# Row attention: a second fixed pair of score banks, the last weighted sum by tiles, tokens turned by groups, and both pairs' high parts cast by VectorE

## The chip, the cores and the metric

One core of one Trainium2 chip runs the whole two-layer block in one launch. The metric is the device time of that launch in microseconds; less is better.

## What is computed

The input is an image batch `x` of shape (2, 128, 48, 48): two images with 128 channels and 2304 tokens each. Layer 0 is a convolution and state-space block with a residual, layer 1 is attention and a mixture of experts on the 2304 tokens of each image. Only the attention of layer 1 is touched:

```python
qkv = x @ w_qkv                      # x: layer-normed tokens, 8 heads of 128
scores = einsum('bhid,bhjd->bhij', q, k) * d ** (-0.5)
A = softmax(scores, axis=-1)         # over 2304 keys
z = einsum('bhij,bhjd->bhid', A, v)
t = t + z @ w_out + b_out
```

## The kernel before

The kernel has four stages: a start, a scan with the first image's state space, the attention of the first image beside more scan work (keys in the partitions), and, from about 1782 to 2761 us, the attention of the second image in `rows_attention_phase`. The experts follow. The change lies in `rows_attention_phase` and in the bank plan `score_ring` ahead of it.

There, 8 heads of 2304 queries make `NF` = 48 query groups of 384; a group is three tiles of 128 queries, so there are `NU` = 144 tiles `n`, and `F, i = divmod(n, 3)`. Weights are folded so that a head's scores are `q` (one projection per group, `project`) against the tokens themselves, and the weighted sum is over the tokens too; `output` applies the folded value and output weights. All is computed at about float32 accuracy with float16 parts: each operand is split in a high and a low float16 part, and a product is three matmuls (high·high, high·low, low·high).

For a tile, `scores` writes five chunks of keys (`KEYS`: four of 512, the last of 256) into PSUM banks out of six (`SCORE_BANKS`), waiting for the exponentials that free them (`SCORE_NEEDS`). VectorE takes a maximum of each chunk (`chunk_max`) and the whole (`whole_max`, which gives the negated maximum as bias). ScalarE then runs the jobs of `JOBS`: a pair of chunks as one instruction of 1024, and three single chunks. For the pair it writes the float32 exponential only (L1701, into the ring `p32` of `PX` = 4 buffers), and VectorE casts it to the high part (`cast_p`, L1748). For the single chunks ScalarE writes the float16 high part itself (L1699) and then the float32 one. GpSimd subtracts the high part from the float32 values, job by job, and writes the low part (L1883). SyncE then issues two transposing DMAs for the tile, high part (L1529) and low part (L1531), into `pT_hi` and `pT_lo`, which hold two groups.

`weighted_sum` works on the group whose three tiles are all transposed: 18 key tiles of 54 matmuls, 128x128 weights (the tokens) against 384 query columns, in three parts spread over three tile loops, beginning in the loop of the third tile of the next group (`BEHIND` = 5). `take_z` copies it out, `output` and `add_output` finish the group.

The order of each engine's work is the order of the program. TensorE's loop n: first score chunk of n, then query projection (i = 0) or output (i = 2), six key tiles of the sum, score chunks 1 to 4. VectorE's loop n: maximum of chunk 0 of n, query copies (i = 0) or output work (i = 2), `cast_p(n - 1)`, copy of the sum (i = 1), maxima of chunks 1 to 4, whole maximum. In the loops of the first groups (`has_group`) layer-norm and router work of the other image lies in between.

Before the tiles, the tokens are layer-normed by groups of three key tiles (`NQ` = 6), split (`tok_hi` by ScalarE, `tok_lo` by GpSimd) and turned to `xT_hi`, `xT_lo` by four transposing DMAs, each a half of nine key tiles.

Of the kernel before, what the change touches and what calls it, by code (L numbers as in the profile page):

```python
# [13 lines left out]
P = 128  # L14
NB = 2
L = 48 * 48
NT = L // P
TT = NB * NT
W = 384
NC = L // W  # L20
# [14 lines left out]
NF = H * NC  # L35
KP = NT // 2
TC = W // P
# [3 lines left out]
BANK = 512  # L41
# [6 lines left out]
NQ = NT // TC  # L48
# [3 lines left out]
ROW_AT = 8  # L52
C_AT = 4
NK = (L + BANK - 1) // BANK
JOBS = [(1, 2), (4,), (0,), (3,)]
NJ = len(JOBS)
SBANKS = 6
NU = NF * TC
PH = 3
# [717 lines left out]

def score_ring():

    free = [(b, 0) for b in range(2, SBANKS)]  # L780
    banks, needs = [], []
    for n in range(NU):
        single = [free.pop(0) for _ in range(3)]
        pair = (n - 1) * NJ + 1 if n else 0
        at = [single[0], (0, pair), (1, pair), single[1], single[2]]
        banks += [b for b, _ in at]
        needs += [x for _, x in at]
        free += [(at[job[0]][0], n * NJ + e + 1) for e, job in enumerate(JOBS) if len(job) == 1]
    return banks, needs


# [622 lines left out]
def rows_attention_phase(nc, m, s):  # L1414
# [74 lines left out]
    def three(k):  # L1489
        return slice(TC * k, TC * k + TC)  # L1490
# [16 lines left out]
    with nc.Block() as block:  # L1507
        @block.sync
        def _(sp):
            def turn_tokens(to, of, j):  # L1510

                nine = slice(NT // 2 * j, NT // 2 * (j + 1))
                return sp.dma_start_transpose(
                    to[:, L // 2 * j:L // 2 * (j + 1)].rearrange("p (r t) -> p r t", r=NT // 2),
                    of[:, nine, :].rearrange("p r c -> p (r c)"))

            for j in range(2):
                sp.wait_ge(hi_in, NC // 2 * (j + 1))
                turn_tokens(xT_hi, tok_hi, j).then_inc(turned[j], 16)
                sp.wait_ge(tok_in, NC * (j + 1))  # L1520
                turn_tokens(xT_lo, tok_lo, j).then_inc(turned[j], 16)
            for n in range(NU):
                F, i = divmod(n, TC)
                at = slice(i * P, (i + 1) * P)
                if i == 0 and F >= 2:
                    sp.wait_ge(pv_done, F - 1)
                sp.wait_ge(cast_in, n + 1)
                sp.wait_ge(exp_hi, (NJ - 1) * (n + 1))
                sp.dma_start_transpose(pT_hi[:, F % 2, :, at], p_hi[:, n % PH, :]).then_inc(pT_hi_in[i], 16)  # L1529
                sp.wait_ge(lo_in, NJ * n + NJ)  # L1530
                sp.dma_start_transpose(pT_lo[:, F % 2, :, at], p_lo[n % PH]).then_inc(pT_lo_in[i], 16)  # L1531
            for i in range(TC):
                sp.wait_ge(pT_hi_in[i], 16 * NF)
                sp.wait_ge(pT_lo_in[i], 16 * NF)

        @block.tensor
        def _(pe):
            def project(F):

                if 0 <= F - 3 < NQ:  # L1540
                    pe.wait_ge(lg_in, F - 2)
                elif F >= 4:
                    pe.wait_ge(o_in, F - 3)
                elif F:
                    pe.wait_ge(ql_in, F)
                if F < NC:
                    pe.wait_ge(turned[F // TC], 32)
                w = slice((F // NC) * P, (F // NC + 1) * P)
                o = misc[:, 0:W]
                nc.tensor.matmul(o, m_hi[:, w], xT_hi[:, cols(F)], start=True, stop=False)  # L1550
                nc.tensor.matmul(o, m_hi[:, w], xT_lo[:, cols(F)], start=False, stop=False)
                nc.tensor.matmul(o, m_lo[:, w], xT_hi[:, cols(F)], start=False, stop=True).then_inc(q_ps, 1)
# [33 lines left out]
            def scores(n, c):  # L1586

                F, i = divmod(n, TC)
                k = NK * n + c
                lo, hi = KEYS[c]  # L1590
                if i == 0 and c == 0:
                    pe.wait_ge(ql_in, F + 1)
                if k == 0:
                    pe.wait_ge(t_in, NQ)
                if k == 2:
                    pe.wait_ge(turned[1], 32)
                if SCORE_NEEDS[k]:
                    pe.wait_ge(exp_in, SCORE_NEEDS[k])
                o = sps[:, SCORE_BANKS[k], 0:hi - lo]
                qh, ql = q_hi[:, F % 2, i * P:(i + 1) * P], q_lo[:, F % 2, i * P:(i + 1) * P]  # L1600
                nc.tensor.matmul(o, qh, xT_hi[:, lo:hi], start=True, stop=False)
                nc.tensor.matmul(o, qh, xT_lo[:, lo:hi], start=False, stop=False)
                nc.tensor.matmul(o, ql, xT_hi[:, lo:hi], start=False, stop=True).then_inc(s_ready, 1)  # L1603

            def weighted_sum(n, first, last):

                F, part = divmod(n - BEHIND, TC)
                if not 0 <= F < NF:
                    return
                if part == 0 and first == 0:  # L1610
                    for i in range(TC):
                        pe.wait_ge(pT_hi_in[i], 16 * (F + 1))
                        pe.wait_ge(pT_lo_in[i], 16 * (F + 1))
                    if F:
                        pe.wait_ge(z_in, F)
                    else:
                        pe.wait_ge(tok_in, 2 * NQ)
                for kt in range(NT // TC * part + first, NT // TC * part + last):
                    hi, lo, o = pT_hi[:, F % 2, kt, :], pT_lo[:, F % 2, kt, :], pvps[:, 0:W]
                    nc.tensor.matmul(o, tok_hi[:, kt, :], hi, start=kt == 0, stop=False)  # L1620
                    nc.tensor.matmul(o, tok_hi[:, kt, :], lo, start=False, stop=False)  # L1621
                    mm = nc.tensor.matmul(o, tok_lo[:, kt, :], hi, start=False, stop=kt == NT - 1)  # L1622
                    if kt == NT - 1:
                        mm.then_inc(pv_done, 1)
# [35 lines left out]
        def _(act):  # L1660
# [19 lines left out]
            for n in range(NU):  # L1680
                T, i = divmod(n, TC)
                if n == 24:
                    act.wait_ge(route.less_top, 1)
                    nc.scalar.activation(route.ex, route.ex, ACT.Exp).then_inc(route.exp, 1)
                act.wait_ge(mneg_in, n + 1)
                if n >= PH:
                    act.wait_ge(pT_hi_in[i], 16 * T)
                for e, job in enumerate(JOBS):
                    k = NJ * n + e
                    lo, hi, bank = KEYS[job[0]][0], KEYS[job[-1]][1], SCORE_BANKS[NK * n + job[0]]  # L1690
                    to_hi, to_32 = p_hi[:, n % PH, lo:hi], p32[:, k % PX, 0:hi - lo]
                    if len(job) == 2:
                        src = sps[:, bank:bank + 2, :].rearrange("p a c -> p (a c)")
                    else:
                        src = sps[:, bank, 0:hi - lo]
                    if k >= PX:
                        act.wait_ge(lo_in, k - PX + 1)
                    if e:
                        nc.scalar.activation(to_hi, src, ACT.Exp, scale=head(T),  # L1699
                                             bias=mneg[:, n % 2:n % 2 + 1]).then_inc(exp_hi, 1)  # L1700
                    nc.scalar.activation(to_32, src, ACT.Exp, scale=head(T),  # L1701
                                         bias=mneg[:, n % 2:n % 2 + 1]).then_inc(exp_in, 1)

        @block.vector
        def _(v):
# [34 lines left out]

            def cast_p(n):

                k = NJ * n
                v.wait_ge(exp_in, k + 1)
                if n >= PH:
                    v.wait_ge(pT_hi_in[n % TC], 16 * (n // TC))
                    v.wait_ge(lo_in, NJ * (n - PH + 1))
                nc.vector.tensor_copy(p_hi[:, n % PH, BANK:3 * BANK], p32[:, k % PX, :]).then_inc(cast_in, 1)  # L1748

            def add_output(F):  # L1750

# [113 lines left out]
        def _(pool):  # L1865
# [7 lines left out]
            for n in range(NU):  # L1873
                T, i = divmod(n, TC)
                for e, job in enumerate(JOBS):
                    lo, hi = KEYS[job[0]][0], KEYS[job[-1]][1]
                    k = NJ * n + e
                    if e == 0 and n >= PH:
                        pool.wait_ge(pT_lo_in[i], 16 * T)
                    if e == 0:  # L1880
                        pool.wait_ge(cast_in, n + 1)
                    pool.wait_ge(exp_in, k + 1)
                    nc.gpsimd.tensor_tensor(p_lo[n % PH][:, lo:hi], p32[:, k % PX, 0:hi - lo], p_hi[:, n % PH, lo:hi],  # L1883
                                            ALU.subtract).then_inc(lo_in, 1)
# [338 lines left out]
```

## Time and profile before

| | |
|---|---|
| Median of three runs | 2841.61 us (2838.0 to 2844.6) |
| The profiled execution | 2845.75 us, span 2844.0 us |
| TensorE clock granted, mean | 0.976 of 2.4 GHz |
| Row attention | about 1782 to 2761 us of the span |
| Its steady part | one query group in 19.07 us |
| ScalarE, float32 exponential of 512, in the stage | 796 ns |
| VectorE, cast of 1024, in the stage | 702 ns |
| GpSimd, subtraction of 1024 / 512 / 256 | 2129 / 1157 / 673 ns |

The profile is one execution. A row of the timeline is an instruction, or several alike in a row; the idle time of the engine ahead of it and what ended it stand in brackets. Ends of matmuls are modelled; their starts are the better clock. The time of the execution is 1.75 us more than the span.

### The profile page before, as it was taken

What the parts mean: (1) busy time and instruction counts of PE and PEld (TensorE: products, weight loads), DVE (VectorE), ACT (ScalarE), POOL (GpSimd) and SP (SyncE); (2) the same over time, 40 slices, a digit from 0 to 9 for tenths busy, and PEclk for the clock granted to TensorE, in tenths of its full rate; (3) what the DMA queues carried; (4) which work ended last, traced back from release to release, by engine and by line L of the source; (5) the groups of instructions that cost most, each with busy time, mean ns of one, the idle gap of its engine ahead of it and who ended that gap; (6) DMA issues with size and microseconds to landing.
All of it is one profiled execution on the core that took longest, in us unless ns stands there. A gap on an engine that the chain in (4) does not pass through costs nothing. (4 is left out here: it accounts for less than half of the span.)

```text
span 2844.0 us, 46817 instructions
## 1 busy us (share of the span) xinstructions
PE 2616.4 (92%) x14560; PEld 1391.7 (49%) x14560; DVE 2399.8 (84%) x4580; ACT 2165.4 (76%) x4261; POOL 2337.8 (82%) x1948
## 2 busy tenths in 40 slices
PE   4777888779999999999999999799999999999989
PEld 2222222345555555555555555455555555555544
DVE  7999999978989999999999997688777777777756
ACT  7455454459999999999999998677777777777746
POOL 2799999849999999999999899577777777777747
PEclk8999999989999999999999999899999999999999
DMA  3666656335555555555555553599999999999960
GB/s 149 179 172 182 159 154 161 123 96 133 134 129 133 130 130 134 128 133 134 134 131 133 128 133 90 98 174 172 187 185 186 185 186 186 187 185 184 187 118 34
DMA packets 745402, 419.13 MB, mean 147 GB/s; under 512 B 689857, under 2 KB 701121, under 8 KB 744002
## 3 DMA queue, kind: packets, MB, share of 16 engines
q1 hardware_dynamic: 745154, 416.15, 68.0%
q8 instruction: 116, 1.90, 0.3%
q14 instruction: 132, 1.08, 0.1%
HBM read 239.12 MB, written 5.90 MB: 86 GB/s over the span
## 5 line engine op out<-in xcount | busy, mean ns | idle before, releaser
L1410 POOL TENSOR_TENSOR p_lo<-p,p_hi 128x768 f16<-128x768 f32 x432 | 711.8, 1648 | 95.6 <-ACT p L1227 95.4
L1701 ACT ACTIVATE p_rows<-s_ps,max_neg,escale 128x1024 f32<-128x1024 f32 (+1 forms) x576 | 483.7, 840 | 244.9 <-DVE max_neg L1723 242.3
L1883 POOL TENSOR_TENSOR u<-p_rows,xt 128x512 f16<-128x512 f32 (+2 forms) x384 | 478.9, 1279 | 130.2 <-DVE xt L1748 130.2
L1226 ACT ACTIVATE p_hi<-s_ps,escale 128x384 f16<-128x384 f32 x864 | 513.6, 594 | 65.5 <-PE s_ps L1008 53.9
L1713 DVE TENSOR_REDUCE max_parts<-s_ps 128x1 f32<-128x512 f32 (+1 forms) x720 | 431.1, 634 | 143.3 <-PE s_ps L1603 139.2
L1298 DVE TENSOR_REDUCE max_parts<-max_ps 128x1 f32<-128x384 f32 x864 | 468.3, 547 | 95.0 <-PE max_ps L1022 77.6
L1227 ACT ACTIVATE p<-s_ps,escale 128x384 f32<-128x384 f32 x864 | 513.4, 594 | 0.0
L1392 POOL TENSOR_TENSOR ch<-h,xt 128x384 f32<-128x384 f32 x384 | 385.1, 1003 | 4.5 <-issue 4.4
L711 POOL TENSOR_TENSOR ch<-h,c_sb 128x512 f32<-128x512 f32 (+1 forms) x320 | 363.1, 1164 | 10.6 <-DVE h L684 6.6
L1253 DVE TENSOR_TENSOR_SCAN h<-da,state,dbx 128x384 f32<-128x384 f32 x320 | 321.1, 1004 | 5.8 <-ACT da L1135 3.8
L1883 POOL TENSOR_TENSOR ur<-p_rows,xt 128x1024 f16<-128x1024 f32 x192 | 240.0, 1282 | 88.7 <-DVE xt L1748 88.1
L1699 ACT ACTIVATE xt<-s_ps,max_neg,escale 128x512 f16<-128x512 f32 (+1 forms) x432 | 307.2, 711 | 0.0
L1022 PE MATMUL max_ps<-xT_hi,q_hi 128*128 128x384 f16 x864 | 284.6, 330 | 17.0 <-DVE max_parts L1298 11.6
L572 PE MATMUL delta_ps<-delta,pick 128*128 128x512 f32 (+1 forms) x640 | 295.7, 593 | 2.9 <-ACT da L643 2.8
L1620 PE MATMUL pv_ps<-pT_hi,tok_hi 128*128 128x384 f16 x864 | 282.8, 327 | 12.9 <-DMA pT_lo<-ur 12.6
L1006 PE MATMUL s_ps<-q_hi,xT_hi 128*128 128x384 f16 x864 | 283.2, 328 | 1.6 <-ACT p L1227 1.5
L1040 PE MATMUL pv_ps<-p_hi,tok_hi 128*128 128x384 f16 x864 | 282.2, 327 | 2.6 <-POOL p_lo L1410 0.2
L1621 PE MATMUL pv_ps<-pT_lo,tok_hi 128*128 128x384 f16 x864 | 283.0, 328 | 0.0
L1622 PE MATMUL pv_ps<-pT_hi,tok_lo 128*128 128x384 f16 x864 | 282.9, 327 | 0.0
L1007 PE MATMUL s_ps<-q_lo,xT_hi 128*128 128x384 f16 x864 | 282.1, 326 | 0.0
L1008 PE MATMUL s_ps<-q_hi,xT_lo 128*128 128x384 f16 x864 | 282.0, 326 | 0.0
L1042 PE MATMUL pv_ps<-p_hi,tok_lo 128*128 128x384 f16 x864 | 281.7, 326 | 0.0
(291 smaller groups left out, 5362.2 us busy)
## 6 DMA issues: line engine op xcount, KB each, us to landing
rows<-rows_dram SPq DMA_DIRECT2D x384, 384.0 KB, 5.1
dx_rows<-rows_dram SPq DMA_DIRECT2D x256, 256.0 KB, 4.2
dx_rows<-rows_dram SPq DMA_DIRECT2D x64, 128.0 KB, 3.0
pick<-in_pick SPq DMA_DIRECT2D x4, 1024.0 KB
xin<-in_xin SPq DMA_DIRECT2D x2, 1152.0 KB, 6.2
xres<-in_xin SPq DMA_DIRECT2D x2, 1152.0 KB, 6.8
pT_hi<-xt SPq DMA_TRANSPOSE x144, 4.8
out<-out_sb SPq DMA_DIRECT2D x8, 256.0 KB, 2.0
```

Source lines behind the costliest of these rows:

```text
L572: nc.tensor.matmul(ring[:, n % 2, 0:hi - lo], s["pick"][:, d, :], delta[:, 0, lo:hi], start=True, stop=True).then_inc(d_ps, 1)
L711: nc.gpsimd.tensor_tensor(prod[:, n % NPROD, 0:hi - lo], hh[:, n % NH, 0:hi - lo], csb[:, lo:hi], ALU.mult).then_inc(prod_in, 1)
L1226: nc.scalar.activation(p_hi[:, n % PR, j, :], src, ACT.Exp, scale=sc).then_inc(exp_hi, 1)
L1227: nc.scalar.activation(p32[:, n % PR, j, :], src, ACT.Exp, scale=sc).then_inc(exp_in, 1)
L1253: nc.vector.tensor_tensor_scan(hh[:, n % HR, :], da[:, n % 3, :], dbx[:, 0:W], state[:, d:d + 1] if c else 0.0, ALU.mult, ALU.add).then_in ...
L1298: nc.vector.tensor_reduce(mxp[:, M % 2, i, c:c + 1], mps[:, n % 2, 0:W], AX.X, ALU.max).then_inc(mx_part, 1)
L1392: nc.gpsimd.tensor_tensor(prod[:, n % HR, :], hh[:, n % HR, :], csb[:, c * W:(c + 1) * W], ALU.mult).then_inc(prod_in, 1)
L1410: nc.gpsimd.tensor_tensor(p_lo[:, n % PR], p32[:, n % PR], p_hi[:, n % PR], ALU.subtract).then_inc(lo_in, 1)
L1699: nc.scalar.activation(to_hi, src, ACT.Exp, scale=head(T), bias=mneg[:, n % 2:n % 2 + 1]).then_inc(exp_hi, 1)
L1701: nc.scalar.activation(to_32, src, ACT.Exp, scale=head(T), bias=mneg[:, n % 2:n % 2 + 1]).then_inc(exp_in, 1)
L1713: nc.vector.tensor_reduce(mxp[:, n % 2, c:c + 1], sps[:, SCORE_BANKS[k], 0:hi - lo], AX.X, ALU.max).then_inc(mx_part, 1)
L1883: nc.gpsimd.tensor_tensor(p_lo[n % PH][:, lo:hi], p32[:, k % PX, 0:hi - lo], p_hi[:, n % PH, lo:hi], ALU.subtract).then_inc(lo_in, 1)
```

## The change

Score banks: chunks 1 and 2 keep banks 0 and 1; chunks 3 and 4 become a second pair in banks 2 and 3; chunk 0 alternates between banks 4 and 5. `JOBS` becomes three jobs: 1024, 768 and 512 columns. ScalarE writes a high part for the single job only; VectorE casts both pairs, with a semaphore count for each, and GpSimd waits for each cast. The high part's transpose waits for two casts and one ScalarE high part instead of one and three.

Tokens: six pairs of transposes, one for each group of three key tiles, with a wait that keeps at most two groups in flight; the query projection and the score chunks wait only for the groups that they read (`turned_to`).

Last sum: for the last group, `last_sum(i)` sums each tile of 128 query columns by itself over all 18 key tiles, as soon as that tile's transposes have landed, in place of the three parts over 384 columns.

```diff
-JOBS = [(1, 2), (4,), (0,), (3,)]
+JOBS = [(1, 2), (3, 4), (0,)]
...
 def score_ring():
-    free = [(b, 0) for b in range(2, SBANKS)]
     banks, needs = [], []
     for n in range(NU):
-        single = [free.pop(0) for _ in range(3)]
-        pair = (n - 1) * NJ + 1 if n else 0
-        at = [single[0], (0, pair), (1, pair), single[1], single[2]]
-        banks += [b for b, _ in at]
-        needs += [x for _, x in at]
-        free += [(at[job[0]][0], n * NJ + e + 1) for e, job in enumerate(JOBS) if len(job) == 1]
+        first, second = ((n - 1) * NJ + 1, (n - 1) * NJ + 2) if n else (0, 0)
+        alone = (n - 2) * NJ + 3 if n >= 2 else 0
+        banks += [4 + n % 2, 0, 1, 2, 3]
+        needs += [alone, first, first, second, second]
     return banks, needs
...
-            for j in range(2):
-                sp.wait_ge(hi_in, NC // 2 * (j + 1))
-                turn_tokens(xT_hi, tok_hi, j).then_inc(turned[j], 16)
-                sp.wait_ge(tok_in, NC * (j + 1))
-                turn_tokens(xT_lo, tok_lo, j).then_inc(turned[j], 16)
+            for j in range(NQ):
+                if j >= 2:
+                    sp.wait_ge(turned[j % 2], 32 * (j // 2))
+                sp.wait_ge(hi_in, j + 1)
+                turn_tokens(xT_hi, tok_hi, j).then_inc(turned[j % 2], 16)
+                sp.wait_ge(tok_in, 2 * (j + 1))
+                turn_tokens(xT_lo, tok_lo, j).then_inc(turned[j % 2], 16)
...
-                sp.wait_ge(cast_in, n + 1)
-                sp.wait_ge(exp_hi, (NJ - 1) * (n + 1))
+                sp.wait_ge(cast_in, 2 * (n + 1))
+                sp.wait_ge(exp_hi, n + 1)
...
+            def turned_to(j):
+                for g in range(max(j - 1, 0), j + 1):
+                    pe.wait_ge(turned[g % 2], 32 * (g // 2 + 1))
...
+            def last_sum(i):
+                pe.wait_ge(pT_hi_in[i], 16 * NF)
+                pe.wait_ge(pT_lo_in[i], 16 * NF)
+                if i == 0:
+                    pe.wait_ge(z_in, NF - 1)
+                at, F = slice(i * P, (i + 1) * P), NF - 1
+                for kt in range(NT):
+                    hi, lo, o = pT_hi[:, F % 2, kt, at], pT_lo[:, F % 2, kt, at], pvps[:, at]
+                    nc.tensor.matmul(o, tok_hi[:, kt, :], hi, start=kt == 0, stop=False)
+                    nc.tensor.matmul(o, tok_hi[:, kt, :], lo, start=False, stop=False)
+                    mm = nc.tensor.matmul(o, tok_lo[:, kt, :], hi, start=False, stop=kt == NT - 1)
+                if i == TC - 1:
+                    mm.then_inc(pv_done, 1)
...
-                    if e:
+                    if len(job) == 1:
                         nc.scalar.activation(to_hi, src, ACT.Exp, scale=head(T),
                                              bias=mneg[:, n % 2:n % 2 + 1]).then_inc(exp_hi, 1)
...
             def cast_p(n):
-                k = NJ * n
-                v.wait_ge(exp_in, k + 1)
                 if n >= PH:
                     v.wait_ge(pT_hi_in[n % TC], 16 * (n // TC))
                     v.wait_ge(lo_in, NJ * (n - PH + 1))
-                nc.vector.tensor_copy(p_hi[:, n % PH, BANK:3 * BANK], p32[:, k % PX, :]).then_inc(cast_in, 1)
+                for e in range(2):
+                    lo, hi = KEYS[JOBS[e][0]][0], KEYS[JOBS[e][-1]][1]
+                    k = NJ * n + e
+                    v.wait_ge(exp_in, k + 1)
+                    nc.vector.tensor_copy(p_hi[:, n % PH, lo:hi], p32[:, k % PX, 0:hi - lo]).then_inc(cast_in, 1)
...
-                    if e == 0:
-                        pool.wait_ge(cast_in, n + 1)
+                    if e < 2:
+                        pool.wait_ge(cast_in, 2 * n + e + 1)
```

## Rows read from the trace of the kernel before

**Rows 1.** The page, busy time of each engine and its share of the span:

```profile
PE 2616.4 (92%) x14560; PEld 1391.7 (49%) x14560; DVE 2399.8 (84%) x4580; ACT 2165.4 (76%) x4261; POOL 2337.8 (82%) x1948
```

**Rows 2.** Waits of TensorE, 1900 to 2700: waiter, releaser: total us, times, longest:

```profile
PE s_ps L1601 <- ACT p_rows L1701: 10.5, 40, 0.9
PE pv_ps L1620 <- DMA pT_lo<-ur: 3.0, 6, 1.4
```

**Rows 3.** Timeline of TensorE, one query group: start, us, instruction, [idle before]:

```profile
2306.02 0.39 PE L1601 MATMUL s_ps<-xT_hi,q_hi 128*128 128x512 f16 x1 [0.21 <-ACT p_rows L1701]
...
2307.43 0.32 PE L1620 MATMUL pv_ps<-pT_hi,tok_hi 128*128 128x384 f16 x1
...
2310.35 0.38 PE L1601 MATMUL s_ps<-xT_hi,q_hi 128*128 128x512 f16 x1
...
2326.50 0.33 PE L1620 MATMUL pv_ps<-pT_hi,tok_hi 128*128 128x384 f16 x1
```

**Rows 4.** Timelines of the other engines, from the maxima to the transpose of tile c:

```profile
2311.20 2.32 DVE L1713 TENSOR_REDUCE max_parts<-s_ps 128x1 f32<-128x512 f32 x4 [1.97 <-PE s_ps L1603]
...
2315.53 0.69 DVE L1748 CAST xt<-p_rows 128x1024 f16<-128x1024 f32 x1
...
2314.00 1.20 ACT L1701 ACTIVATE p_rows<-s_ps,max_neg,escale 128x1024 f32<-128x1024 f32 x1 [2.18 <-DVE max_neg L1723]
...
2316.35 4.99 POOL L1883 TENSOR_TENSOR ur<-p_rows,xt 128x1024 f16<-128x1024 f32 x4 [2.00 <-DVE xt L1748]
...
2321.37 2.47 SPq L1531 DMA_TRANSPOSE pT_lo<-ur  x1
```

**Rows 5.** Timelines of ScalarE, VectorE and GpSimd at the first tile, a:

```profile
2301.18 1.20 ACT L1701 ACTIVATE p_rows<-s_ps,max_neg,escale 128x1024 f32<-128x1024 f32 x1 [1.53 <-DVE max_neg L1723]
2302.28 0.56 ACT L1699 ACTIVATE xt<-s_ps,max_neg,escale 128x256 f16<-128x256 f32 x1
...
2302.41 0.69 DVE L1748 CAST xt<-p_rows 128x1024 f16<-128x1024 f32 x1 [0.67 <-ACT p_rows L1701]
...
2303.24 4.99 POOL L1883 TENSOR_TENSOR u<-p_rows,xt 128x1024 f16<-128x1024 f32 x4 [1.06 <-DVE xt L1748]
```

**Rows 6.** Timelines of VectorE and GpSimd where two of their operations meet:

```profile
1816.87 1.16 POOL L1883 TENSOR_TENSOR u<-p_rows,xt 128x512 f16<-128x512 f32 x1
...
1817.29 1.28 DVE L1748 CAST xt<-p_rows 128x1024 f16<-128x1024 f32 x1
...
1955.21 2.13 POOL L1883 TENSOR_TENSOR u<-p_rows,xt 128x1024 f16<-128x1024 f32 x1 [1.06 <-DVE xt L1748]
...
1955.32 2.18 DVE L758 TENSOR_TENSOR router_exp<-lg,top 128x144 f32<-128x144 f32 x1
...
1963.33 0.30 DVE L745 TENSOR_TENSOR cand<-cand,order 128x144 f32<-128x144 f32 x1
...
1963.55 2.12 POOL L1883 TENSOR_TENSOR u<-p_rows,xt 128x1024 f16<-128x1024 f32 x1 [3.23 <-DVE xt L1748]
```

**Rows 7.** The page, a costly group: columns are busy, mean ns | idle before:

```profile
L1410 POOL TENSOR_TENSOR p_lo<-p,p_hi 128x768 f16<-128x768 f32 x432 | 711.8, 1648 | 95.6 <-ACT p L1227 95.4
```

**Rows 8.** Timelines of ScalarE and the DMA queue at the stage's first tiles:

```profile
1810.97 1.20 ACT L1701 ACTIVATE p_rows<-s_ps,max_neg,escale 128x1024 f32<-128x1024 f32 x1 [6.77 <-DVE max_neg L1723]
...
1821.18 1.21 ACT L1701 ACTIVATE p_rows<-s_ps,max_neg,escale 128x1024 f32<-128x1024 f32 x1 [0.46 <-DVE max_neg L1723]
...
1830.39 2.73 SPq L1531 DMA_TRANSPOSE pT_lo<-ur  x1
```

**Rows 9.** Timelines: three 128-column matmuls, then the end of the last sum:

```profile
1701.38 0.33 PE L979 MATMUL misc_ps<-ident,max_neg 128*128 128x128 f16 x3
...
2741.92 2.50 SPq L1531 DMA_TRANSPOSE pT_lo<-ur  x1
...
2746.79 0.48 PE L1620 MATMUL pv_ps<-pT_hi,tok_hi 128*128 128x384 f16 x1 [5.66 <-DMA pT_lo<-ur]
...
2757.52 0.56 DVE L1739 COPY xres<-pv_ps 128x384 f32<-128x384 f32 x1 [14.20 <-PE pv_ps L1622]
```

More of the change, by code:

```diff
@@ L1510, in turn_tokens @@
             def turn_tokens(to, of, j):
-                nine = slice(NT // 2 * j, NT // 2 * (j + 1))
                 return sp.dma_start_transpose(
-                    to[:, L // 2 * j:L // 2 * (j + 1)].rearrange("p (r t) -> p r t", r=NT // 2),
-                    of[:, nine, :].rearrange("p r c -> p (r c)"))
-            for j in range(2):
-                sp.wait_ge(hi_in, NC // 2 * (j + 1))
-                turn_tokens(xT_hi, tok_hi, j).then_inc(turned[j], 16)
-                sp.wait_ge(tok_in, NC * (j + 1))
-                turn_tokens(xT_lo, tok_lo, j).then_inc(turned[j], 16)
+                    to[:, j * W:(j + 1) * W].rearrange("p (r t) -> p r t", r=TC),
+                    of[:, three(j), :].rearrange("p r c -> p (r c)"))
+            for j in range(NQ):
[5 more added lines that the diff above has]
+                turn_tokens(xT_lo, tok_lo, j).then_inc(turned[j % 2], 16)
             for n in range(NU):
@@ L1546, in project @@
                 if F < NC:
-                    pe.wait_ge(turned[F // TC], 32)
+                    turned_to(F)
                 w = slice((F // NC) * P, (F // NC + 1) * P)
@@ L1594, in scores @@
                     pe.wait_ge(t_in, NQ)
-                if k == 2:
-                    pe.wait_ge(turned[1], 32)
+                if k < NK:
+                    turned_to((hi - 1) // W)
                 if SCORE_NEEDS[k]:
@@ L1608, in weighted_sum @@
                 if not 0 <= F < NF:
+                    return
+                if F == NF - 1:
+                    if first == 0:
+                        last_sum(part)
                     return
@@ L1692, in _ @@
                     if len(job) == 2:
-                        src = sps[:, bank:bank + 2, :].rearrange("p a c -> p (a c)")
+                        src = sps[:, bank:bank + 2, :].rearrange("p a c -> p (a c)")[:, 0:hi - lo]
                     else:
```

## Prediction

> **What bounds the kernel now.** I read the busy shares of the page first: in the third stage, row attention, which is the only one touched, three engines are near their limits, so a share alone decides nothing [rows 1]. Then the table of who waited for whom in the steady part of that stage: TensorE waited only 13.5 us of 800, 10.5 us of it before the first score chunk of a tile, for ScalarE to release a score bank, and 3.0 us for a landed low-part transpose [rows 2]. So TensorE is almost the bound, and the rest is a question of which loop closes last. For that I took one query group (three tiles; a, b, c) out of the timeline and call P the start of the weighted sum in the loop of tile c, 2307.43; the next P is 2326.50, one group is 19.07 us [rows 3]. TensorE's own share of it: 18 matmuls of 384 columns take 2.92 us, 0.4225 ns a column; 20736 columns of sums, 20736 of scores and 1152 of queries are 18.0, and the outputs 0.76 (1.41 from 2306.02 to P, less 0.65 for the score chunk between): 18.77. The missing 0.3 is the bank wait.
>
> The second loop is nearly as long: P, scores of c (maxima from P+3.77), exponential at P+6.57, VectorE's cast at P+8.10, GpSimd's four subtractions from P+8.92 to P+13.91, transpose out at P+13.94 [rows 4], and TensorE is released at most 5.13 after that (19.07 - 13.94) and 4.87 in the one clean wait at the end (2741.92 to 2746.79 [rows 9]); I take 5.0. That is 18.94. Taking the bank wait away therefore gains at most 0.3 a group, and 0.13 if the transposes stay as they are.
>
> **The change part by part.** *Banks.* Chunks 1, 2 and chunks 3, 4 each get a fixed pair, chunk 0 alternates between two banks and waits for an exponential two tiles back. The wait of [rows 2] goes. Next in line are the transposes (18.94) and TensorE itself (18.77).
>
> *ScalarE.* It loses the 256 and one 512 high-part exponential, and two float32 ones merge to one of 768; by its rows (0.56 for 256, 1.20 for 1024, starts 1.10 apart after the large one [rows 5]) the 768 takes 0.99. About 1.3 us a tile go, but ScalarE sat idle for its maximum anyway: worth nothing by itself. What counts is where the second exponential ends: with E the start of the first, at E+1.10+0.99 = E+2.09, so the new second cast can start at E+2.12 to 2.13 (the cast follows its exponential by 0.03 [rows 5]).
>
> *GpSimd.* 1024, 256, 512, 512 become 1024, 768, 512. The 768 is priced by the same operation of the stage before, 1.65 [rows 7]; with 2.13 and 1.16 [rows 6] and 0.04 overlap each that is 4.86 instead of 4.99 [rows 4].
>
> *VectorE's second cast*, the part that decides. Its own length is 0.55: the 1024 cast is 0.69, and once free it needs 0.54 (the subtraction ends at 1818.03, the cast at 1818.57 [rows 6]), so a quarter fewer columns save 0.14. Standing alone, 0.47 a tile would be covered by VectorE's waits. But it doesn't stand alone. In [rows 6] a cast that starts inside a GpSimd operation lasts 1.28 and ends 0.54 after it, and an operation of 144 columns that starts 0.11 after a 1024 subtraction lasts 2.18, to the subtraction's end; the same small operation started 0.22 ahead of a subtraction takes 0.30 and the subtraction its usual 2.12. So whoever is first keeps the other out for a whole operation. The Trainium skill's page "SBUF — State Buffer", section "SBUF: two separate sides", states this as an exclusive lock on a shared port pair; by that rule too the change puts the cast against the subtraction that the first cast has just released. The trace agrees (2.18 in place of 0.30).
>
> Who is first depends on the tile. *Tile a*: VectorE is idle when the exponential ends, casts at E+1.23, and GpSimd starts at E+2.06 [rows 5], 0.07 ahead of the second cast at E+2.13. The cast loses and ends at E+2.06+2.13+0.41 = E+4.60. *Tiles b and c*: the first cast is late (output or query work lies ahead of it; P+8.10 instead of E+1.23 = P+7.80 for c [rows 4]), the second follows it at 0.60, GpSimd is ready at 0.82: the cast wins and delays the subtraction by at most 0.33; I take 0.2.
>
> Now the group, from P. Tile c undisturbed: casts 8.10 and 8.70, subtractions 8.92+0.2+4.86 = 13.98, out at 14.02, TensorE released at 19.02. Tile a (E = P+12.90): second cast ends P+17.50. Behind it on VectorE are the copy of the sum (0.64) and the four maxima of b, which start at P+18.1, not P+15.94 (2.2 late); an exponential follows its first maximum by 2.80 [rows 4], so b has E = P+20.9. Scores of the next c need that exponential's banks: P+22.1 against P+21.94, 0.16 lost. Casts of b at P+22.4 and 23.0, its subtractions end at 22.4+0.82+0.2+4.86 = P+28.3. The maxima of c wait for that cast: from P+23.45, E = P+26.25; query work; its first cast, due at P+27.8, falls into b's last subtraction, ends at 28.3+0.54 = P+28.85; subtractions 28.98+0.2+4.86 = P+34.05, TensorE released at P+39.1. So this group is 20.05 where the one ahead is 19.02. In the group after it, c's late subtractions (to P'+15.0) hold back a's first cast, due at P'+14.3; the second cast is then ready in time and wins, and b is only 0.4 late. So the long group comes every second time: 39.1 for two against 38.14, **+0.48 a group** with the wait at 5.0, +0.3 if releases take 4.85, nothing or less if one of the collisions misses. In the groups 0 to 8, where layer work already delays the casts, they win throughout: 0. For the 39 others I take +0.4, nearer to the 5.0: **+16**.
>
> *Start.* Tokens turned by groups: the first query comes earlier, but the last keys still need the last group, so the first exponential (1810.97 [rows 8]) gains some 1.4 (0 to 2). The first two tiles find VectorE idle and lose as a does: exponential to exponential becomes 4.6+2.8 = 7.4. The third tile's low part leaves 9.2 after its own exponential, now and then; that is 14.8 + 9.2 = 24.0 after the first exponential instead of 19.4 [rows 8], less the 1.4: **+3** (bounds -1.4 and +4.6), and the first weighted sum waits for it. SP's queue also takes twelve small transposes for four; they end before the tiles' own begin, 0.
>
> *Last sum.* Now TensorE is done with all else at 2741.1, idles 5.66 for tile c's transpose, and needs from 2746.79 to the copy at 2757.52 [rows 9], a third of it at the lower clock (0.48 against 0.33 a matmul). Afterwards tiles a and b are summed in that gap: 54 matmuls of 128 columns each at 0.056 (three in 0.33, whose last takes 0.22 [rows 9]) are 3.0 a tile, to 2747.2, then c to 2750.2, copy at 2750.4: **-7**. The row is one of three matmuls, not 54; at the 0.1 that the weight loads could take in the worst case (16 us, to 2757.3) the gain is 0. The Trainium skill's page "TensorE: Matmul & The Clock Gate", section "Back-to-back issue gap", gives about 81 ns for a stream of 128-column matmuls with loads; by that the three sums take 13.1 and the gain is 3. I stay with the row.
>
> Sum against the profiled execution (2845.75, span 2844.0): +16 +3 -7 = +12, 2858. That execution lies 4.1 above the median of the three runs, 2841.61; against the median 2853.6, predicted **2853**.
>
> **The rivals.** (1) *The collision is absorbed, ends faster.* Tile a's cast loses, but b's late exponential is still early enough for TensorE, and c's first cast misses b's last subtraction; it decides from 0.45 less anywhere on that chain (P+28.3 against P+27.8). Then the transposes alone set 18.9 to 19.0: 39 x -0.13 = -5, start -1, tail -7: 2828. For it: VectorE waited 1.97 for scores ahead of c's maxima [rows 4]; against: that slack is no more than the 2.2 that is lost. (2) *TensorE-bound*: releases at 4.7 and no lateness, 39 x -0.31 -8: 2821. (3) *A loss in every group*: if c's late subtractions don't push a's cast past GpSimd's start, each group pays 0.9: +35 +3 -7, 2873. (4) *The clock falls* in the gap of about 1.2 ahead of the long groups' sums: after 5.66 idle the first matmul takes 0.48 [rows 9], the 1.2 GHz level, after the 0.2 of [rows 3] they don't; between them no row decides. Some 1.6 us for each of 19 gaps: 2883. (5) *Half a loss*, b wins back what a loses before c: +0.2 a group, 2846.
>
> **How the numbers follow.** Forecast 0.45, (1) 0.15, (2) 0.10, (3) 0.12, (4) 0.08, (5) 0.10. Range: from between (1) and (2) to above (3): 2825 to 2877. The forecast's own range is 2847 to 2862 (tail 0 to -7, group +0.3 to +0.5). A measurement of this kernel can tell about 0.2%, 5.7 us, from no change: below 2835.9 lie (1) and (2), 0.25 less a little, 0.24; above 2847.3 (3), (4) and most of the forecast, 0.60; between 0.16.
>
> **What the profile will show.** Right: second casts of about 0.55 in two tiles of three, of 2.4 to 2.5 in the third; TensorE's wait for the bank gone and one for the low part's transpose in its place, about 1 us every second group; groups alternating near 19.0 and 20.0; at the end three sums of 3 us with no idle ahead of the first. Wrong, if no second cast exceeds 1 us, if the groups are even, or if 54 small matmuls take 4 us or more. The race in tile a is won or lost by 0.07 us: if the 768 exponential ends 0.2 earlier than interpolated, the cast is first and rivals (1) and (2) take over.

## Result and the profile after

The changed kernel took 2849.24 us (median of five runs, 2846.0 to 2856.0) against 2841.61 (five runs, 2837.3 to 2844.6): a ratio of 1.0035, 95% interval 1.002 to 1.005. It is slower by 0.35%, some 8 to 10 us, where 11.4 were forecast. Its profiled execution is the lowest of its five (2846.01, span 2844.2), that of before lies above all five of its runs (2845.75, span 2844.0), so the difference of the two spans says nothing; what follows is read inside the stage.

The busy line of the page [rows 1] and TensorE's waits, 1900 to 2700 [rows 2], of the kernel after:

```profile
PE 2604.8 (92%) x14668; PEld 1394.2 (49%) x14668; DVE 2474.3 (87%) x4724; ACT 1969.0 (69%) x3829; POOL 2353.9 (83%) x1804
```

```profile
PE pv_ps L1642 <- DMA pT_lo<-ur: 15.0, 37, 1.6
PE s_ps L1604 <- ACT p_rows L1723: 7.8, 5, 3.1
PE misc_ps L1575 <- DVE xres L1761: 3.3, 2, 1.8
```

The shares show little. The waits show three things: the bank wait of 10.5 us in 40 pieces is gone; 37 waits for the low part's transpose, 0.4 each, have taken its place; and there are seven new waits, 11.1 us together. The same view of 1940 to 2025 gives the second and third line once more, with the same numbers: all seven lie in the loops with the router's steps or right behind them.

As a ruler I take the issue of the low-part transpose of each group's third tile, on the DMA queue: 48 marks, 47 intervals.

| part of the stage | before | after | difference | forecast |
|---|---|---|---|---|
| first matmul (1782.20, 1778.38) to the first mark (1830.39, 1828.41) | 48.2 | 50.0 | +1.8 | +3 |
| intervals 1 to 5 | 104.2 | 102.1 | -2.1 | 0 |
| intervals 6 to 9, with the router's steps | 80.4 | 91.4 | +11.0 | 0 |
| intervals 10 to 47 | 727.0 | 729.0 | +2.0 | +16 |
| last mark (2741.92, 2750.87) to the copy of the last sum (2757.52, 2759.22) | 15.6 | 8.4 | -7.2 | -7 |
| sum | | | +5.5 | +12 |

The router's intervals were 19.6, 20.4, 20.8, 19.5 and are 19.6, 23.8, 24.9, 23.1. A steady one was 19.07 and is 19.05; none alternates. The stage accounts for +5.5; what the medians show beyond that (7.6) isn't placed by two single executions. Nor is every row of the table an effect of the change: the profile of *last_only* below, whose code is that of before up to the last sum, has 46.8 and 103.0 in the first two rows for 48.2 and 104.2. A difference of 1 to 1.5 there says nothing, so of the -2.1 only some 1 us can be the change's.

The race at a steady tile a, timelines of ScalarE, VectorE, GpSimd and TensorE, after [rows 3, 5]:

```profile
2212.53 1.20 ACT L1723 ACTIVATE p_rows<-s_ps,max_neg,escale 128x1024 f32<-128x1024 f32 x1 [2.90 <-DVE max_neg L1745]
2213.87 0.69 DVE L1772 CAST xt<-p_rows 128x1024 f16<-128x1024 f32 x1 [0.77 <-ACT p_rows L1723]
...
2214.65 0.56 DVE L1772 CAST xt<-p_rows 128x768 f16<-128x768 f32 x1
...
2214.70 2.50 POOL L1907 TENSOR_TENSOR u<-p_rows,xt 128x1024 f16<-128x1024 f32 x1 [1.11 <-ACT p_rows L1723]
...
2218.68 0.32 PE L1642 MATMUL pv_ps<-pT_hi,tok_hi 128*128 128x384 f16 x1 [0.19 <-DMA pT_lo<-ur]
```

With E = 2212.53, the second cast starts at E+2.12, as worked out, and lasts 0.56. But the first one starts at E+1.34 where E+1.23 was read off before, and so GpSimd comes 0.05 after the second cast, not 0.07 ahead of it. The cast wins; the subtraction pays, 2.50 for 2.13. It is so in nearly every tile; by shape, 2000 to 2700, columns busy, mean ns | idle before:

```profile
L1772 DVE CAST xt<-p_rows 128x768 f16<-128x768 f32 x109 | 60.8, 558 | 3.3
...
L1907 POOL TENSOR_TENSOR u<-p_rows,xt 128x1024 f16<-128x1024 f32 x73 | 178.0, 2438 | 72.0 <-ACT p_rows L1723 40.9 <-DVE xt L1772 31.1
...
L1907 POOL TENSOR_TENSOR ur<-p_rows,xt 128x1024 f16<-128x1024 f32 x36 | 83.5, 2320 | 71.6 <-DVE xt L1772 71.6
```

Only the stage's first two tiles lose it, as forecast. VectorE and GpSimd, after, at the first of them:

```profile
1807.11 0.69 DVE L1772 CAST xt<-p_rows 128x1024 f16<-128x1024 f32 x1 [0.17 <-ACT p_rows L1723]
...
1807.94 2.12 POOL L1907 TENSOR_TENSOR u<-p_rows,xt 128x1024 f16<-128x1024 f32 x1 [10.36 <-DVE xt L1772]
...
1807.99 2.49 DVE L1772 CAST xt<-p_rows 128x768 f16<-128x768 f32 x1 [0.19 <-ACT p_rows L1723]
```

Its exponential starts at 1805.87, the cast at E+1.24, not E+1.34. The router's loops, after: VectorE, GpSimd and TensorE [rows 6]:

```profile
1967.64 0.39 PE L1604 MATMUL s_ps<-xT_hi,q_hi 128*128 128x512 f16 x1 [1.24 <-ACT p_rows L1723]
...
1976.74 0.39 PE L1604 MATMUL s_ps<-xT_hi,q_hi 128*128 128x512 f16 x1 [3.09 <-ACT p_rows L1723]
...
1977.65 2.50 POOL L1907 TENSOR_TENSOR u<-p_rows,xt 128x1024 f16<-128x1024 f32 x1 [3.75 <-ACT p_rows L1723]
...
1978.41 1.90 DVE L743 TENSOR_TENSOR cand<-lg_rest,top 128x144 f32<-128x144 f32 x1
...
1985.50 0.56 DVE L1772 CAST xt<-p_rows 128x768 f16<-128x768 f32 x1
...
1985.66 2.38 POOL L1907 TENSOR_TENSOR u<-p_rows,xt 128x1024 f16<-128x1024 f32 x1 [2.74 <-DVE xt L1772]
...
1985.98 2.23 DVE L745 TENSOR_TENSOR cand<-cand,order 128x144 f32<-128x144 f32 x1
```

Both second casts win here too. But the router's two-input operations, 0.3 alone [rows 6], come behind both casts and so under the subtraction that these have released: 1.90 and 2.23. Maxima, exponentials and banks follow late, and TensorE waits up to 3.1. Behind that wait it runs at the lower clock for a moment: from 1978.1 to 1981.4 the granted clock is 0.50 (the 1.2 GHz level) and its 512-column matmuls start 0.43 apart instead of 0.22. An estimate from these rows: at most some 1.6 us of the +11.0, half of the 3.3.

The tail, after: DMA queue, TensorE and VectorE [rows 9]:

```profile
2749.58 0.22 PE L1617 MATMUL pv_ps<-pT_hi,tok_hi 128*128 128x128 f16 x1
2749.64 0.22 PE L1618 MATMUL pv_ps<-pT_lo,tok_hi 128*128 128x128 f16 x1
...
2750.87 3.39 SPq L1529 DMA_TRANSPOSE pT_lo<-ur  x1
...
2756.01 0.22 PE L1617 MATMUL pv_ps<-pT_hi,tok_hi 128*128 128x128 f16 x1 [0.23 <-DMA pT_lo<-ur]
...
2759.22 0.56 DVE L1761 COPY xres<-pv_ps 128x384 f32<-128x384 f32 x1 [7.29 <-PE pv_ps L1619]
```

Tiles a and b are summed before c's transpose lands, their matmuls 0.056 apart; the wait for it is 0.23 where it was 5.66.

### The profile page after: what moved, and what is told of

It reads as the page before. It is cut to its first block and busy times, and to the rows that moved or that the text cites. A ratio compares the mean times of both kernels' runs of the same rounds, so it can differ in the third digit from the quotient of the medians.

```text
span 2844.2 us, 46761 instructions
## 1 busy us (share of the span) xinstructions
PE 2604.8 (92%) x14668; PEld 1394.2 (49%) x14668; DVE 2474.3 (87%) x4724; ACT 1969.0 (69%) x3829; POOL 2353.9 (83%) x1804
## 5 line engine op out<-in xcount | busy, mean ns | idle before, releaser
L1723 ACT ACTIVATE p_rows<-s_ps,max_neg,escale 128x1024 f32<-128x1024 f32 (+2 forms) x432 | 413.3, 990 | 455.7 <-DVE max_neg L1745 455.7
L1907 POOL TENSOR_TENSOR u<-p_rows,xt 128x1024 f16<-128x1024 f32 (+2 forms) x288 | 492.8, 1736 | 123.9 <-DVE xt L1772 77.1
L1642 PE MATMUL pv_ps<-pT_hi,tok_hi 128*128 128x384 f16 x846 | 275.6, 326 | 19.3 <-DMA pT_lo<-ur 19.1
L1604 PE MATMUL s_ps<-xT_hi,q_hi 128*128 128x512 f16 (+1 forms) x720 | 261.4, 363 | 23.0 <-ACT p_rows L1723 15.7
L1038 PE MATMUL pv_ps<-p_lo,tok_hi 128*128 128x384 f16 x864 | 281.7, 326 | 0.0
L1644 PE MATMUL pv_ps<-pT_hi,tok_lo 128*128 128x384 f16 x846 | 275.7, 326 | 0.0
```

The costliest lines, as they stand in the source:

```text
L1723: nc.scalar.activation(to_32, src, ACT.Exp, scale=head(T), bias=mneg[:, n % 2:n % 2 + 1]).then_inc(exp_in, 1)
```

## Experiments

Three theories went in. A: the loss sits in the router's loops, since both casts and the subtraction come ahead of the router's operations. C: the steady race is won only because of the order of waits ahead of the first cast: the change puts the wait for the exponential last, and an idle VectorE then starts 0.1 later. The third (B in the texts below) is the rival of both: the cost is the second cast's on VectorE as such, or the tokens' small transposes. D and E are narrower: D, the order of waits decides nothing; E, turning the tokens by groups gains nothing. All ratios are against the kernel before on the same chip, with their 95% interval, from five rounds.

**The router's steps first** (from after):

```diff
-                if 0 < n <= NU:
-                    cast_p(n - 1)
                 if n == 22:
                     v.wait_ge(lg_in, NQ)
                 if 22 <= n < 30:
                     route.step(v, 2 * (n - 22))
                     route.step(v, 2 * (n - 22) + 1)
+                if 0 < n <= NU:
+                    cast_p(n - 1)
```

> The changed kernel with the two router steps of tile loops 22 to 29 put ahead of the casts on VectorE instead of behind them. Theory A, the router: behind two casts the first step starts 1.1 to 1.2 us after the first cast, after GpSimd has begun its 1024 subtraction, and is shut out until that ends; behind one cast it started 0.22 ahead of it. Four groups take 91.4 us there against 80.4 before. A expects groups back at 20 to 20.5 and 2849 - 11 = 2838 us. Rival B, the second cast itself takes the time, in every tile: moving the steps changes nothing, 2849, and the groups 6 to 9 stay at 23 to 25 us.

Measured: 2835.75 us, 0.9990 (0.9979 to 1.0002). That is 0.0045 below after, 12.8 us. Intervals 6 to 9 are 19.66, 19.62, 19.78, 19.06; the steady ones stay at 19.05. VectorE, then TensorE's waits 1900 to 2700:

```profile
1975.65 0.33 DVE L745 TENSOR_TENSOR cand<-cand,order 128x144 f32<-128x144 f32 x1
1976.02 0.30 DVE L747 TENSOR_REDUCE first<-cand 128x18 f32<-128x144 f32 x1
1976.24 1.15 DVE L1772 CAST xt<-p_rows 128x1024 f16<-128x1024 f32 x2
```

```profile
PE pv_ps L1642 <- DMA pT_lo<-ur: 15.4, 40, 1.1
```

The router's operations fit into the wait for the exponential, all but two at their own 0.3 (0.42 and 0.98), and the seven waits are gone. Theory A holds: the order on VectorE in eight loops was worth more than the whole loss.

**The wait for the exponential ahead of the buffer waits** (from after, as before had it):

```diff
-                if n >= PH:
-                    v.wait_ge(pT_hi_in[n % TC], 16 * (n // TC))
-                    v.wait_ge(lo_in, NJ * (n - PH + 1))
                 for e in range(2):
...
                     v.wait_ge(exp_in, k + 1)
+                    if e == 0 and n >= PH:
+                        v.wait_ge(pT_hi_in[n % TC], 16 * (n // TC))
+                        v.wait_ge(lo_in, NJ * (n - PH + 1))
```

> The changed kernel with the wait for the exponential put back ahead of the two buffer waits in the cast (the order of before). In the profile after, an idle VectorE starts the first cast 0.13 us after the exponential ends, before the change 0.03; the second cast then starts 0.04 ahead of GpSimd's subtraction, and wins. Theory C, a race decided by that 0.1 us: the first cast comes 0.1 earlier, GpSimd with it, and now it is ahead of the second cast, which cannot come earlier than its own exponential; in one tile of three the second cast lasts 2.4 to 2.5 us, and the time is 0.4 us a group more over 38 groups, 2849 + 15 = 2864 us. Rival D, the order of the waits doesn't set the 0.1 us, or the cast wins a close race anyway: 2849, all second casts at 0.56.

Measured: 2866.41 us, 1.0093 (1.0075 to 1.0112). The same operations and the same waits, in another order, cost 0.0058 more than after, 16 us. ScalarE, VectorE and GpSimd at a tile a, then VectorE's first cast at tile c of the same three and at the next tile a:

```profile
2220.01 1.20 ACT L1723 ACTIVATE p_rows<-s_ps,max_neg,escale 128x1024 f32<-128x1024 f32 x1 [2.90 <-DVE max_neg L1745]
2221.25 0.69 DVE L1772 CAST xt<-p_rows 128x1024 f16<-128x1024 f32 x1 [0.68 <-ACT p_rows L1723]
2222.08 2.13 POOL L1907 TENSOR_TENSOR u<-p_rows,xt 128x1024 f16<-128x1024 f32 x1 [1.01 <-DVE xt L1772]
2222.13 2.49 DVE L1772 CAST xt<-p_rows 128x768 f16<-128x768 f32 x1 [0.19 <-ACT p_rows L1723]
...
2234.50 1.12 DVE L1772 CAST xt<-p_rows 128x1024 f16<-128x1024 f32 x1
...
2240.19 1.15 DVE L1772 CAST xt<-p_rows 128x1024 f16<-128x1024 f32 x1 [0.68 <-ACT p_rows L1723]
```

E+1.24, E+2.07, E+2.12, and the lost cast ends at E+4.61: the forecast's chain (1.23, 2.06, 2.13, 4.60), in another kernel. Its second collision is there too, at c: a first cast of 1.12 in place of 0.69. So is what the forecast has after it: at the next tile a, c's late subtractions hold the first cast back (1.15), and that tile's second cast wins. 26 second casts last over 1.5 us (2 in after), and the groups alternate: 19.07, 20.58, 19.14, 19.72, 19.60, 19.06, 20.08, 19.17, 20.25. TensorE's wait for the low part, 1900 to 2700:

```profile
PE pv_ps L1642 <- DMA pT_lo<-ur: 25.2, 21, 1.9
```

Theory C holds: the order decides who wins. The first two tiles of after fit it: up to n = 2 there is no buffer wait, the cast starts at E+1.24, and loses.

**The lost race without the router's loops** (the same edit in the kernel with the router's steps first):

> route_first (the changed kernel with the router steps ahead of the casts, 0.999 of before) with the exponential's wait ahead of the buffer waits, so that GpSimd wins the race in the first tile of a group. Theory C: groups alternate near 19.1 and 19.7 to 20.5, 38 groups x 0.4 = 15 us, ratio 1.004 to 1.005. If most of wait_order's 17 us came from the router loops, 1.000.

Measured: 2855.66 us, 1.0056 (1.0043 to 1.0069), 0.0066 or 18.7 us above the kernel with the router's steps first. Intervals 10 to 47 sum to 748.7 for 728.9. That is 0.52 an interval, where the forecast took 0.4 and had 0.48 as its upper value; so +16 was about the right price of the lost race, and the loss is what didn't happen. Two intervals, of 22.4 and 22.2, stand out; the other 36 give 0.38 each. The first of the two is the prediction's clock rival, once. TensorE waited 2.64 for the low-part transpose issued at 2521.78, 6.7 behind the issue where 5.0 is usual, and behind the wait the clock fell to the 1.2 GHz level. TensorE, then the windows (length; busy time and count of TensorE, its weight loads, VectorE, ScalarE and GpSimd; granted clock, DMA share, GB/s):

```profile
2528.50 0.32 PE L1642 MATMUL pv_ps<-pT_hi,tok_hi 128*128 128x384 f16 x1 [2.64 <-DMA pT_lo<-ur]
```

```profile
2529.50:2532.90 3.40, 3.40 (x12) 1.60 (x11) 0.00 (x0) 0.00 (x0) 3.40 (x3) 0.50 1.11 212
```

The 18 other waits of this kind from 2000 to 2735, of 0.9 to 2.0 us, are the gaps of the long groups, for which that rival was priced; the granted clock is 1.00 from 2000 to 2520 and from 2533 to 2735, so there it didn't come true. In the last interval, 22.2, the granted clock is 1.00 too; what makes it long wasn't found (*wait_order* has a last one of 22.3).

**ScalarE writes the high part of the second pair again** (from after: one cast on VectorE, SyncE's waits for the high part counted to match, everything else as changed):

```diff
...
-                    if len(job) == 1:
+                    if e:
                         nc.scalar.activation(to_hi, src, ACT.Exp, scale=head(T),
...
-                for e in range(2):
+                for e in range(1):
...
-                    if e < 2:
-                        pool.wait_ge(cast_in, 2 * n + e + 1)
+                    if e == 0:
+                        pool.wait_ge(cast_in, n + 1)
```

> The changed kernel with the high part of the second pair written by ScalarE again (an extra exponential of 768), VectorE casting the first pair only; banks, jobs, last sum and tokens as changed. Theory A: the router region is as before, groups 6 to 9 at 19.5 to 20.8, the rest as in the changed kernel: 2849 - 11 = 2838, and 1 to 2 less for the first tiles, whose second casts lasted 2.4 us. Rival B, the second cast costs nothing and the pair of banks or the transposes by groups do: 2849.

Measured: 2831.79 us, 0.9969 (0.9958 to 0.9980), 0.0066 or 18.7 us below after. By the ratio that is 5 us below the 2838 of theory A, though groups 6 to 9 didn't return to 19.5 to 20.8: they take 24.3, 21.8, 19.5 and 20.0. A steady group takes 18.86, near the prediction's floor of 18.77 for TensorE. By shape, 2000 to 2700, and TensorE's waits 1900 to 2700:

```profile
L1907 POOL TENSOR_TENSOR u<-p_rows,xt 128x1024 f16<-128x1024 f32 x73 | 155.5, 2130 | 89.4 <-DVE xt L1772 89.4
```

```profile
PE pv_ps L1642 <- DMA pT_lo<-ur: 7.3, 11, 2.0
PE s_ps L1604 <- ACT p_rows L1723: 1.5, 6, 0.3
PE misc_ps L1575 <- DVE xres L1761: 1.4, 1, 1.4
```

The subtraction is back at 2.13 and the loop over the transposes is short enough. So even a won race costs: 0.31 in the subtractions of tiles a and b, 0.19 in those of c, which is the 0.19 by which a steady group of after exceeds one here (19.05 against 18.86). The second pair of banks by itself is sound: in these steady groups it gains 0.21 over before (19.07), where the prediction had 0.13 to 0.3.

**The last sum by tiles alone** (from before: the new function, shown with the change, and its call):

```diff
...
+                if F == NF - 1:
+                    if first == 0:
+                        last_sum(part)
+                    return
```

> The kernel before with the last weighted sum by tiles as its only change. In the profile after, the copy of the last sum comes 8.3 us after the last low-part transpose is issued, against 15.6 before: 7.2 us. If the three parts of the change simply add, this kernel takes 2841.6 - 7 = 2834.6 us (ratio 0.9975). If the 7 us are regained later (the experts' first matmuls start at the lower clock either way), it takes 2841.

Measured: 2830.05 us, 0.9969 (0.9956 to 0.9981), so -8.8 us (-5.4 to -12.5), which holds the -7.2 of the table. From the last mark to the copy it is 8.7 (2733.70 to 2742.41) instead of 15.6.

**Tokens turned by groups alone** (from before: six groups of three tiles for two halves of nine, and `turned_to` for TensorE's waits; the loop on SyncE):

```diff
-            for j in range(2):
-                sp.wait_ge(hi_in, NC // 2 * (j + 1))
+            for j in range(NQ):
+                if j >= 2:
+                    sp.wait_ge(turned[j % 2], 32 * (j // 2))
+                sp.wait_ge(hi_in, j + 1)
...
```

> The kernel before with the tokens turned by groups as its only change. In the profile after, a transpose of three key tiles occupies the queue for 1.2 to 1.3 us, as long as one of nine before, and the last of the twelve leaves 22.4 us after the stage's first matmul, against 21.9 for the last of four. Theory E: the first exponential can't come earlier, since its last scores need the last keys, so nothing is gained: within 1 us of before, 2839.6 on this chip's scale. My prediction's term was -1.4 us: 2838.

Measured: 2844.57 us, 1.0015 (1.0006 to 1.0024): it costs 1.7 to 6.8 us, where -1.4 was forecast and theory E had 0 within 1. The DMA queue, whose second column is how long it was held:

```profile
1789.70 1.31 SPq L1512 DMA_TRANSPOSE xT_hi<-tok_hi  x1
1791.08 1.22 SPq L1512 DMA_TRANSPOSE xT_lo<-tok_lo  x1
1792.35 1.25 SPq L1512 DMA_TRANSPOSE xT_hi<-tok_hi  x1
...
1801.47 1.25 SPq L1512 DMA_TRANSPOSE xT_lo<-tok_lo  x1
1802.82 1.20 SPq L1512 DMA_TRANSPOSE xT_hi<-tok_hi  x1
```

A transpose of three tiles holds the queue for 1.2 to 1.3 us, hardly less than one of nine did (1.26 to 1.41). Twelve of them, back to back, are 15 us, and the last goes out 24.0 after the stage's first matmul (1780.05 to 1804.07) instead of 21.9; the first mark comes 50.9 after it, for 48.2 in before and 46.8 in *last_only*. So 2.7 to 4.1 of the cost lie ahead of the first mark. That the queue is what delays it is a reading of these numbers, not shown: the first exponential is later by only 0.8 to 2.3 (29.6 after the first matmul; 28.8 in before, 27.4 in *last_only*).

**Combinations.** Four more kernels put the parts together, with the router's steps first or not. *act_halves* is the kernel with ScalarE's high part and the tokens in halves; *act_route* and *last_route* move the router's steps first in the kernel with ScalarE's high part and in the one with the last sum alone; *best* has all of what helped.

> The kernel act_casts (banks, jobs and last sum as changed, ScalarE writing the second pair's high part) with the tokens turned by halves again. With theory E, 2831.8 within 1 us. If twelve small transposes cost the queue time, it is 1 to 2 us faster.

> The kernel act_casts with the router steps ahead of the cast. If the second router step is shut out by GpSimd even behind one cast (in the trace of before a 144-column step takes 2.18 us in several of these loops), moving both ahead frees it, and the groups 5 to 8, 24.3, 21.8, 19.5 and 20.0 us in act_casts, fall by some 2 to 5 us in all: 2827 to 2830. If those groups are long for another reason (the gap of 1.95 us at 1936, behind which the clock is at its lower level), 2831.

> The kernel before with the last sum by tiles and the router steps ahead of the cast, banks and jobs as before. The same reasoning: groups 7 and 8 of before are 20.4 and 20.8 us where 19.1 would be the steady length, so 2 to 3 us below last_only: 2827.5. If the steps only trade one delay for another: 2830.

> The pair of banks with ScalarE writing the second pair's high part, the last sum by tiles, tokens by halves, and the router steps ahead of the cast: act_halves and act_route in one. If the parts add: act_halves is at 0.9954 of before, the router steps gave act_casts 0.0013, so 0.994, some 2824 on the scale of 2840.8. If tokens by halves and the steps regain the same wait, 0.9955.

| kernel | us | ratio | 95% |
|---|---|---|---|
| act_halves | 2829.16 | 0.9954 | 0.9941 to 0.9967 |
| act_route | 2826.96 | 0.9956 | 0.9943 to 0.9969 |
| last_route | 2828.85 | 0.9962 | 0.9948 to 0.9976 |
| best | 2823.27 | 0.9948 | 0.9934 to 0.9962 |

Most of the intervals overlap, so the order among these four isn't settled; each is faster than the kernel before. As for the expectations: *act_halves* is 2.6 us below *act_casts* (4.3 by the ratios) where 1 to 2 were expected, *act_route* is in its range by the ratio, and *last_route* and *best* don't decide between their two alternatives. *best* is before with the second pair of banks, the last sum by tiles, and the router's steps ahead of the casts, tokens and casts left as they were: 11 to 19 us faster than before, and 25 less than the change as made (0.0087). Moving the router's steps is worth most where the second cast is on VectorE (12.8 us); in *act_route* the seventh interval goes from 21.8 to 20.0, in *last_route* the seventh and eighth from 20.4 and 20.8 to 19.8 and 19.9, 2 to 4 us in all by the ratios, which are from two chips and overlap.

The parts as differences of ratios times 2840: the last sum by tiles -8.8, tokens by groups +4.3, the second pair of banks -4.3 (*act_halves* against the last sum alone, on two chips and with overlapping intervals, so the weakest of the four; the profiles bear it out, 720.8 against 727.6 for intervals 10 to 47), the second cast on VectorE +18.7. They sum to +9.9, the 0.35% measured. That is less of a test than it looks: the last sum, *act_halves*, *act_casts* and after are one chain, whose steps must add up; what the sum tests is that the tokens by groups cost 0.0015 both alone and between *act_halves* and *act_casts*.

The +18.7 divides further. With the router's steps first, the second cast costs 0.0034, 9.7 us (*route_first* 0.9990 against *act_route* 0.9956, two chips); 38 steady groups of 0.19 are 7.2 of it. So about half of its price comes through the router's steps and the rest is the longer subtraction in every group.

## Why the prediction was right, and where it was wrong

The side was right (slower by over 0.2%, given 0.60), and the time, 2853 against 2849.2, is near; but that is luck: the term that carried the forecast, +16 for a race lost every second group, wasn't there, and an unforeseen +11 in the router's loops took its place. By its own signs the prediction was wrong: the groups are even, and no steady second cast exceeds 1 us.

- *Tile a: cast second, GpSimd first.* This step failed: "casts at E+1.23, and GpSimd starts at E+2.06 ..., 0.07 ahead of the second cast at E+2.13". The diff moves the wait for the exponential behind the buffer waits, and the start went to E+1.34. I took the start from the rows of before without asking whether the change alters how the instruction waits. The step after it (the lost cast ends at E+4.60, a long group every second time) is confirmed in both kernels that keep the old order. The prediction named this point as the one that could turn it, by a margin of 0.07, though it looked for the cause in the exponential's end (which was right, E+2.12). Term: +16 forecast, +2 measured. The prediction added that with the cast first rivals (1) and (2) take over, groups of 18.9 or less and 2828 or 2821 us; the cast was first, but the groups stayed at 19.05. One slip is in the working: with releases at 4.85 its own sums (34.05 + 4.85 = 38.9 for two groups, less 38.14) give +0.38 a group, not +0.3; 0.38 is also what *race_only* showed.
- *Groups 0 to 8.* "the casts win throughout: 0" failed. They do win, but a won cast isn't free there: behind it stand the router's operations, which now always meet the subtraction. Term: 0 forecast, +11 measured, -12.8 us when undone. The rows of before had the collision (2.18 for 0.30 [rows 6]); I used it for the cast and not for what is queued behind the cast on VectorE.
- *The delay of the subtraction.* "at most 0.33; I take 0.2": 0.31 in tiles a and b, 0.19 in c. Right for c, which closes the loop: 19.02 worked out for the undisturbed group, 19.05 measured.
- *The rival that the collision is absorbed* needed the cast to lose; the TensorE-bound one needed releases at 4.7. Neither occurred in after; without the second cast the groups are 18.86, so what kept TensorE from its floor was that cast. The clock rival needed gaps: after has none over 1.1 past 2030, *race_only* has them and its clock fell behind one of 19. In after, past the stage's first groups, the clock fell once, behind the 3.1 us wait in the router's loops, where no rival looked for it.
- *Start.* +3 forecast, +1.8 measured (+3.2 against *last_only*); two tiles lost as worked out, and from the first exponential to the first mark it is 22.5 for 19.4, +3.1 where +4.6 was worked out. The tokens' share had the wrong sign: -1.4 (and 0 for twelve transposes in place of four) was forecast, and alone they cost +4.3. That the first exponential comes 27.5 after the first matmul, for 28.8 in before, is no sign of the gain: *last_only*, with the tokens in halves, has 27.4.
- *Last sum.* -7 forecast, -7.2 in the profile, -8.8 as a part. The 0.056 of three matmuls [rows 9] held for 162 of them. By the figure of the Trainium skill, page "TensorE: Matmul & The Clock Gate", section "Back-to-back issue gap", about 81 ns each, the gain would have been 3 (an estimate); the trace doesn't agree with it in this place.

## What to carry to other kernels

When work is handed to another engine, price not only the handed instruction but what stands behind it in that engine's queue, and what its release starts on the third engine: here a cast of 0.56 us cost 19 us, about half of it through router steps queued behind it and the rest through the subtraction that it lengthened in every group. A step that small and movable goes into a wait that the queue has anyway, ahead of the instruction that waits. Where two engines race within 0.1 us, the order of the waits ahead of an instruction is part of the timing, and a diff that reorders them has to be read as a change of its own.

## What the runs showed of the hardware

- An idle VectorE started its cast 0.04 after the end of the exponential (E+1.24, the exponential lasts 1.20) when the wait for it came ahead of two waits long satisfied, or alone, and 0.14 after it (E+1.34) when it came behind them. That the order does it is shown by the two kernels that differ in nothing else; by what mechanism, no trace shows.
- 0.05 us of a head start was enough for a cast of 768 columns to keep GpSimd's subtraction waiting, and 0.05 us for the subtraction to keep the cast out until its end (2214.65 against 2214.70, 2222.08 against 2222.13). The price is lopsided: 1.93 for the cast that loses, 0.2 to 0.4 for the subtraction that loses.
- A DMA transpose of three 128 x 128 tiles held the queue almost as long as one of nine (1.25 against 1.3 us).
- TensorE's granted clock fell from the 2.4 to the 1.2 GHz level right behind waits of 1.95, 2.64 and 3.09 us (in *act_casts*, *race_only* and after) and stayed at 1.00 through 18 waits of 0.9 to 2.0 in *race_only*.
- Left open: intervals of 23.6 us at the start of the stage in the kernels with ScalarE's high part (22.0 in *best*), where others have 20.4, but the profile of before 22.1; and of 24.3 at the sixth, only with ScalarE's high part and tokens by groups, where others have 19.6. In the sixth, TensorE was idle for 1.95 until 1936.34, for the low-part transpose issued at 1929.77 (6.6 behind the issue where 5.0 is usual), and the wait came first: up to it the granted clock was 1.00, behind it 0.51, the 1.2 GHz level. *act_route* has the same late transpose (issued 1932.51, released 1939.20). Why it lands late, no trace shows. The table of windows, ScalarE's high part restored (granted clock before the last two numbers):

```profile
1930.00:1936.00 6.00, 4.39 (x26) 2.58 (x24) 5.10 (x13) 4.14 (x6) 4.84 (x3) 1.00 0.98 135
1937.00:1940.00 3.00, 3.00 (x14) 2.15 (x13) 0.15 (x2) 1.59 (x3) 0.00 (x0) 0.51 1.16 227
```
